# Expert biases seeded into the PSUM banks by ScalarE, and one rstd instruction for two expert tiles

## The chip, the cores and the metric

The kernel runs on one core of a Trainium2 chip. TensorE (PE), VectorE (DVE), ScalarE (ACT), GpSimd (POOL) and SyncE (SP) run side by side and wait for each other by semaphores. Only TensorE, VectorE and ScalarE work on PSUM here. The metric is the device time of one execution in microseconds (us), lower is better.

## The reference

```python
def _L0_ffn_ref(x, W_proj, b_proj, W_gate, W1, b1, ln1_g, ln1_b, W2, b2, ln_g, ln_b):
    capacity = max(int(CAPACITY_FACTOR * N / E), 1)
    x_flat = (jnp.einsum('bsd,de->bse', x, W_proj) + b_proj).reshape(N, d_)
    routing_weights = jax.nn.softmax(x_flat @ W_gate, axis=-1)
    ew, ei = jax.lax.top_k(routing_weights, 1)
    ...
    top_scores, top_idx = jax.lax.top_k(masked, capacity)
    tok = x_flat[top_idx]
    h = jnp.einsum('ecd,edh->ech', tok, W1) + b1[:, None, :]
    h = _layernorm(h, ln1_g[:, None, :], ln1_b[:, None, :])
    h = jax.nn.gelu(h, approximate=False)
    out_e = jnp.einsum('ech,ehd->ecd', h, W2) + b2[:, None, :]
    ...
    final = _layernorm(outputs.reshape(b_, s_, d_), ln_g, ln_b)
    return final
...
    h = _layernorm(x, axis=-1) * (1 + ca) + sa
    x = x + ga * _L0_attn_ref(h, ...)
    h = _layernorm(x, axis=-1) * (1 + cb) + sb
    x = x + gb * _L0_ffn_ref(h, ...)
    return x
```

x has 4 batches of 1024 tokens by 128. The first branch is a state-space mixer. The second sends each token to one of E = 8 experts with a hidden width H = 512; its two biases b1 (8 x 512) and b2 (8 x 128) are what the change touches. Everything is fp32.

## The kernel before

The mixer, the router and the placing of tokens take up to about 138 us. Token rows of 3 x 128 numbers (the projected token, the residual row, the gain row) stand in DRAM as `rows`. The expert stage works through MAX_TILES = 39 tiles of 128 tokens, each of one expert, whose number is read from a small table at run time (`texpi` on ScalarE, `texpr` on TensorE).

A tile t passes these steps; u = t mod RING (3) names its buffers and PSUM banks:

- GpSimd gathers its rows by an indirect DMA (`gather`, L607), five tiles ahead. TensorE transposes the token into bank 4 (`rows_in`, L1506), ScalarE copies it to XT (`copy_xt`, L812).
- `up` (L1516): one 128x512 product, recorded as two matmuls, into bank u. L1520 adds b1 to it: the bias, split into three bf16 parts in three rows, times `ones3`.
- VectorE takes the statistics of the bank (L1212, L1234) and the variance plus epsilon (`ve`, L1243). GpSimd raises it to -1/2 (`rs`, L626, ALU.pow). VectorE normalises the bank into NH (L1222).
- `turn` (L1526): four transposes into bank 3. `gelu` (L820): four activations by ScalarE with the expert's gain and shift; before them it loads the expert's number into a register (L815).
- `down` (L1535): four products, recorded as eight matmuls, into bank 5+u; L1537 adds b2 by another bias product.
- VectorE takes the output's statistics (L1215), subtracts the mean and multiplies by the token's gain row (L1228, FO), and, with the rstd, adds the residual row (L1239). GpSimd scatters the row to the result (`scatter`, L616).

GpSimd's rstd for tile t's hidden rows and tile t-3's output rows is one instruction over two columns, one per tile step: `pow`, gather, scatter, in this order, 42 times with the ends. VectorE's step (`expert_step`) has the fixed order: hidden statistics, output statistics, normalise the tile before, scale the output before, means, finish the output, variance. TensorE's step (`tile_step`) is up(t+2), rows_in(t+3), down(t-1), turn(t). ScalarE's is copy_xt(t+3), gelu(t). All orders are written by hand; nothing is scheduled by a planner. TensorE's and VectorE's loops hold nine tiles (XRING, the gathered rows' buffers), ScalarE's hold three; GpSimd's is unrolled. At each turn of its loop TensorE loads the numbers of the experts into 12 registers.

SyncE loads the expert weights and the bias parts before the stage, and writes the token rows as each batch is projected (L470).

## Time and profile before

| what | value |
|---|---|
| median of 3 runs (lowest, highest) | 287.15 us (286.02, 287.5) |
| the profiled execution | 288.67 us |
| its span in the profile | 286.6 us |
| PE busy | 254.8 us (89%) |
| DVE busy | 216.1 us (75%) |
| ACT busy | 157.8 us (55%) |
| POOL busy | 173.8 us (61%) |
| chain that ended last, on PE | 67% |

Busy shares are means over the whole span; the expert stage, from about 138 us to 280 us, is the part that the change touches. The rows below name the engine, the line, what it writes and reads, and in square brackets how long the engine sat idle before and what released it ("issue" where the profile shows nothing that it waited for). PE's names with `x2` or `x8` are several matmul records merged.

### The profile page before, as it was taken

Reading aid. Unit: us, or ns where it says so; the run is one execution under the profiler, and the core shown is the slowest. Engines: PE = TensorE matmul, PEld = TensorE weight load, DVE = VectorE, ACT = ScalarE, POOL = GpSimd, SP = SyncE. Lnnn points to the kernel's source line nnn. Section 1 sums busy time; section 2 is a strip of 40 time slices with the busy share of each in tenths; the row PEclk is TensorE's granted clock in tenths of the full one; section 3 lists DMA queues with packets and bytes.
Section 4 is the critical chain, followed back from the end, with each engine's and each line's share of the span. In section 5 each row is a group of like instructions: output and inputs, shape, how many; then the busy total and the mean of one; then the engine's idle time right before and its main releaser. Section 6 shows DMA issues by size and latency. Waiting matters only on the chain.

```text
span 286.6 us, 6472 instructions
## 1 busy us (share of the span) xinstructions
PE 254.8 (89%) x1755; PEld 166.5 (58%) x1756; DVE 216.1 (75%) x873; ACT 157.8 (55%) x420; POOL 173.8 (61%) x220
## 2 busy tenths in 40 slices
PE   0998899989989999898999999999999999999640
PEld 0555565689967677554446565655566655566530
DVE  7789996988945999898377877767777777778530
ACT  3669757698513687579134554445454445555410
POOL 6669763000750666410576888888888888886560
PEclk9999999999999999999999999999999999999975
DMA  5940189952929699980232223222222222220000
GB/s 149 243 148 1 34 210 281 269 146 54 239 57 350 190 334 310 286 247 2 69 104 78 74 73 85 83 83 72 73 68 76 84 83 78 73 68 27 19 5 0
DMA packets 47313, 35.29 MB, mean 123 GB/s; under 512 B 4582, under 2 KB 42589, under 8 KB 47162
## 3 DMA queue, kind: packets, MB, share of 16 engines
q1 hardware_dynamic: 42312, 24.71, 31.3%
q0 software_dynamic: 3744, 9.77, 11.9%
q10 hardware_dynamic: 1234, 0.53, 0.8%
q8 instruction: 11, 0.18, 0.3%
q14 instruction: 12, 0.10, 0.1%
HBM read 24.34 MB, written 11.08 MB: 124 GB/s over the span
## 4 chain that ended last, share of the span: by engine, by line
PE 67%; DVE 8%; POOL 6%; DMA 5%; issue 4%; SPq 4%; ACT 3%; POOLq 0%; DVEq 0%; ACTq 0%
PE PS L1535 14%; PE PS L1516 12%; PE PS L1526 8%; PE PS L1520 4%; PE PS L1506 3%; PE PS L1270 3%; DMA BIG<-k_pad 3%; PE PS L1415 2%; PE PS L1411 2%; PE PS L1443 2%; DMA X<-in_L_attn_x_dram 2%; POOL rs L535 2%; PE PS L1537 2%; PE PS L1350 2%; PE PS L1320 2%
## 5 line engine op out<-in xcount | busy, mean ns | idle before, releaser
L820 ACT ACTIVATE V<-PS,gb1T 128x128 f32<-128x128 f32 x156 | 58.6, 456 | 59.5 <-PE PS L1526 58.2
L607 POOL DMA_INDIRECT SBk<-rows,idgi x39 | 41.8, 1072 | 22.8 <-DVE idsi L1186 15.2
L1535 PE MATMUL PS<-BIG,V 128*128 x312 | 47.8, 295 | 0.9 <-DVE Wst L1228 0.9
L616 POOL DMA_INDIRECT out_dram<-Wst,idsi x39 | 39.6, 1017 | 11.1 <-DVE Wst L1239 7.4
L1535 PEld LDWEIGHTS PS<-BIG,V 128*128 128x128 f32 x312 | 44.3, 202 | 3.0 <-issue 1.3
L1222 DVE TENSOR_SCALAR V<-PS,mv,rs 128x512 f32<-128x512 f32 x39 | 31.5, 806 | 18.4 <-POOL rs L626 17.8
L1516 PE MATMUL PS<-BIG,V 128*128 x78 | 40.7, 603 | 2.4 <-issue 1.6
L626 POOL TENSOR_TENSOR rs<-ve,half 128x2 f32<-128x2 f32 x42 | 30.6, 728 | 11.0 <-DVE ve L1243 10.1
L1212 DVE BATCH_NORM_STATS2 st<-PS 128x6 f32<-128x512 f32 x39 | 27.1, 694 | 6.5 <-PE PS L1520 6.0
L1526 PE MATMUL PS<-ident,V 128*128 128x128 f32 x156 | 25.5, 286 | 1.7 <-ACT V L820 1.7
L578 POOL TENSOR_TENSOR Hh<-Hh,outb 128x1024 f32<-128x1024 f32 x4 | 9.5, 2415 | 23.7 <-ACT SBk L733 23.7
L1215 DVE BATCH_NORM_STATS2 st<-PS 128x6 f32<-128x128 f32 x39 | 11.5, 296 | 14.3 <-PE PS L1537 14.1
L1520 PEld LDWEIGHTS PS<-BIG,ones 3*128 3x128 bf16 x39 | 3.5, 90 | 29.0 <-issue 29.0
L1526 PEld LDWEIGHTS PS<-ident,V 128*128 128x128 f32 x156 | 16.4, 140 | 4.4 <-ACT V L820 2.0
L585 POOL TENSOR_TENSOR rs<-ve,half 128x4 f32<-128x4 f32 x8 | 8.1, 1017 | 17.6 <-DVE ve L1062 16.5
L1270 PE MATMUL PS<-MOD,ident 128*128 128x512 f32 x40 | 18.1, 594 | 0.0
L535 POOL TENSOR_TENSOR rs<-ve,half 128x4 f32<-128x4 f32 x16 | 16.6, 1038 | 1.3
L812 ACT COPY V<-PS 128x128 f32<-128x128 f32 x39 | 10.6, 273 | 11.2 <-PE PS L1506 10.8
L688 ACT ACTIVATE NR<-Hh,nb,rs 128x128 f32 (+1 forms) x32 | 13.2, 481 | 6.1 <-DVE nb L889 6.1
L1320 PE MATMUL PS<-inwG,NTt 128*128 128x256 f32 x64 | 15.3, 382 | 0.9 <-ACT NTt L694 0.9
L1320 PEld LDWEIGHTS PS<-inwG,NTt 128*128 128x128 f32 x64 | 12.0, 190 | 6.6 <-ACT NTt L694 3.4
L1315 PE MATMUL PS<-row_in,pick 128*128 128x512 f32 x32 | 15.1, 593 | 0.0
(254 smaller groups left out, 517.6 us busy)
## 6 DMA issues: line engine op xcount, KB each, us to landing
BIG<-k_pad SPq DMA_DIRECT2D x32, 256.0 KB, 5.7
BIG<-in_L_ffn_W_dram SPq DMA_DIRECT2D x1, 2048.0 KB, 9.8
rows<-GL SPq DMA_DIRECT2D x4, 512.0 KB, 4.5
rows<-Hh SPq DMA_DIRECT2D x8, 256.0 KB, 4.6
out_dram<-Hh SPq DMA_DIRECT2D x8, 256.0 KB, 4.4
rows<-U SPq DMA_DIRECT2D x4, 512.0 KB, 4.4
X<-in_L_attn_x_dram SPq DMA_DIRECT2D x3, 512.0 KB, 6.4
Wst<-la_rows SPq DMA_DIRECT2D x1, 1024.0 KB, 5.2
```

Source lines behind the costliest of these rows:

```text
L535: g.tensor_tensor(rs[:, w, h, :], ve[:, w, h, :], half[:, 0:HT], ALU.pow).then_inc(done, 1)
L607: pool.indirect_dma_start(out=XG[:, u, :], out_offset=None, in_=rows, in_offset=bass.IndirectOffsetOnAxis(ap=idgi[:, t:t + 1], axis=0), bo ...
L616: pool.indirect_dma_start(out=out_rows, out_offset=bass.IndirectOffsetOnAxis(ap=idsi[:, t:t + 1], axis=0), in_=FO[:, t % RING, :], in_offs ...
L626: g.tensor_tensor(rs1[:, t % RING, :], ve1[:, t % RING, :], half[:, 0:2], ALU.pow).then_inc(s_rsd1, 1)
L820: a.activation(AT[:, u, k, :], PS[:, 3, P * k:P * k + P], ACT.Gelu, bias=gb1T[:, 1, bass.ds(e, 1), k], scale=gb1T[:, 0, bass.ds(e, 1), k]) ...
L1212: last = v.bn_stats(st1[:, u, 0, :], PS[:, u, :])
L1222: v.tensor_scalar(NH[:, w, :], PS[:, w, :], mv1[:, w, 0, 0:1], rs1[:, w, 0:1], ALU.subtract, ALU.mult).then_inc(s_nh, 1)
L1270: m.matmul(PS[:, bank, :], ident[:], rows, start=True, stop=True)
L1320: last = m.matmul(dst, NTt[:, HT * h + i, :], inwG[:], start=False, stop=True, skip_group_check=True)
L1516: m.matmul(PS[:, u, :], XT[:, u, :], W1s[:, bass.ds(e, 1), :].rearrange("p a h -> p (a h)"), start=True, stop=False)
L1526: last = m.transpose(PS[:, 3, P * k:P * k + P], NH[:, u, P * k:P * k + P], ident[:])
L1535: m.matmul(dst, AT[:, u, k, :], W2s[:, bass.ds(e, 1), k, :].rearrange("p a d -> p (a d)"), start=(k == 0), stop=False)
```

## The change

- **Biases.** SyncE broadcasts b1 to all 128 partitions (B1R, 2 MB, in the room of Z) and b2 (B2R, 0.5 MB, in the room of St), behind its last token rows. From tile 3 on ScalarE copies the expert's b1 row into bank u (`seed_hidden`) and its b2 row into bank 5+u (in `gelu`), and the products of `up` and `down` add onto them; the bias products stay for tiles 0 to 2. The first copy has a register load of its own, the second shares that of `gelu`: ScalarE now loads an expert's number twice per tile.
- **Pairs.** Tiles 1 to 36 go in pairs: VectorE gathers four variances (two hidden, two outputs; the outputs are four and five tiles behind the later hidden tile of the pair) and GpSimd raises them with one instruction. Tile 0 and the last two hidden tiles, and the last six outputs, go singly. There are 25 such rounds in place of 42 steps. VectorE's rounds are unrolled.
- **Buffers.** Twelve gathered rows (XRING) in place of nine, TensorE's loop twelve tiles long with 15 registers, six result rows (FRING) in place of three.

```diff
-XRING = 3 * RING
+XRING = 12
+PAIRED = range(1, MAX_TILES - 3, 2)
+FRING = 6
...
+        hidden_rounds = [(0,)] + [(t, t + 1) for t in PAIRED] + [(MAX_TILES - 2,), (MAX_TILES - 1,)]
+        out_rounds = [(), (), (0,)] + [(t, t + 1) for t in PAIRED[:-2]] + [(t,) for t in range(PAIRED[-2], MAX_TILES)]
...
+            sp.wait_ge(s_tp2, 2 * B)
+            sp.dma_start(B1R.rearrange("p e h -> p (e h)"),
+                         bass.AP(tensor=b1.tensor, offset=0, ap=[[0, P], [1, E * H]])).then_inc(s_bs, 16)
+            sp.dma_start(B2R.rearrange("p e d -> p (e d)"),
+                         bass.AP(tensor=b2.tensor, offset=0, ap=[[0, P], [1, E * D]])).then_inc(s_bs, 16)
...
+            for r in range(len(out_rounds)):
+                at, cols = rstd_columns(r)
+                pool.wait_ge(s_var1, r + 1)
+                g.tensor_tensor(rs1[:, at, cols], ve1[:, at, cols], half[:, cols], ALU.pow).then_inc(s_rsd1, 1)
+                while gathered < min(2 * r + 1 + AHEAD, MAX_TILES):
+                    gather(gathered)
...
+            def seed_hidden(t, u):
+
+                e = act.value_load(texpi[0:1, bass.ds(t, 1)], min_val=0, max_val=E - 1)
+                act.wait_ge(s_nh, t - RING + 1)
+                a.copy(PS[:, u, :], B1R[:, bass.ds(e, 1), :].rearrange("p a h -> p (a h)")).then_inc(s_sh, 1)
+
             def gelu(t, u, first):
                 e = act.value_load(texpi[0:1, bass.ds(t, 1)], min_val=0, max_val=E - 1)
+                if not first:
+                    act.wait_ge(s_fo, t - RING + 1)
+                    a.copy(PS[:, 5 + u, 0:D], B2R[:, bass.ds(e, 1), :].rearrange("p a d -> p (a d)")).then_inc(s_so, 1)
                 act.wait_ge(s_hp, t + 1)
...
                 for u in range(RING):
                     copy_xt(RING * i + u + RING, u, False)
+                    seed_hidden(RING * i + u + RING, u)
                     gelu(RING * i + u, u, False)
...
+                if normed:
+                    hidden_normed(normed[0])
+                if ready:
+                    out_ready(ready[0])
                 if hidden:
...
+                    stats = hidden_stats(hidden[0])
+                if len(ready) == 2:
+                    out_ready(ready[1])
+                if hidden:
+                    last = hidden_means(hidden[0], stats)
+                if len(outs) == 2:
+                    out = out_stats(outs[1])
+                if len(normed) == 2:
+                    hidden_normed(normed[1])
+                if len(outs) == 2:
+                    out = last = out_means(outs[1], out)
+                if len(hidden) == 2:
+                    stats = hidden_stats(hidden[1])
+                if len(outs) == 2:
+                    out_scaled(outs[1], out)
+                if len(hidden) == 2:
+                    last = hidden_means(hidden[1], stats)
+                if hidden or outs:
+                    spread(r, last)
+                for t in next_out:
+                    out = out_means(t, out_stats(t))
+                    out_scaled(t, out)
...
+                if seeded:
+                    pe.wait_ge(s_sh, t - RING + 1)
+                last = m.matmul(PS[:, u, :], XT[:, u, :], W1s[:, bass.ds(e, 1), :].rearrange("p a h -> p (a h)"),
+                                start=not seeded, stop=seeded, skip_group_check=True)
...
+                if not seeded:
+                    last = m.matmul(PS[:, u, :], ones3[:], BR1[:, bass.ds(e, 1), :].rearrange("p a h -> p (a h)"),
+                                    start=False, stop=True, skip_group_check=True)
```

GpSimd in the expert stage, before (`rs<-ve` is the `pow`, `SBk<-rows` a gather, `out_dram<-Wst` a scatter; the first scatter and what follows):

```order
L626 TENSOR_TENSOR rs<-ve,half 128x2 [waits hidden_variance_ready]
L607 DMA SBk<-rows,idgi 128x384 [waits expert_rows_ready]
L616 DMA out_dram<-Wst,idsi 4096x128 [waits expert_rows_ready,shifted_rows_in_result,row_numbers_ready]
L626 TENSOR_TENSOR rs<-ve,half 128x2 [waits hidden_variance_ready]
L607 DMA SBk<-rows,idgi 128x384 [waits expert_rows_ready]
L616 DMA out_dram<-Wst,idsi 4096x128 [waits expert_rows_ready]
```

And now, rounds 2 to 5 (the gathered rows' last four buffers lie in BIG):

```order
L661 TENSOR_TENSOR rs<-ve,half 128x3 [waits hidden_variance_ready]
L641 DMA BIG<-rows,idgi 128x384 x2
L650 DMA out_dram<-Wst,idsi 4096x128 [waits expert_rows_ready,shifted_rows_in_result,row_numbers_ready]
L661 TENSOR_TENSOR rs<-ve,half 128x4 [waits hidden_variance_ready]
L641 DMA BIG<-rows,idgi 128x384 x2
L650 DMA out_dram<-Wst,idsi 4096x128 [waits expert_rows_ready] x2
L661 TENSOR_TENSOR rs<-ve,half 128x4 [waits hidden_variance_ready]
L641 DMA SBk<-rows,idgi 128x384 [waits expert_rows_ready] x2
L650 DMA out_dram<-Wst,idsi 4096x128 [waits expert_rows_ready] x2
```

One `pow` now stands in front of two gathers and two scatters.

ScalarE in its loop, before, the third of three tiles (`V<-PS` COPY is copy_xt, TENSOR_LOAD the load of the expert's number; three more activations follow):

```order
L812 COPY V<-PS 128x128 [waits hidden_ready,gathered_transposed]
L815 ISA
L815 TENSOR_LOAD texpi
L815 ISA x2
L820 ISA [waits expert_out,hidden_transposed]
L820 ACTIVATE V<-PS,gb1T 128x128
```

And now (`PS<-Z` is the seed of b1, `PS<-St` that of b2):

```order
L850 COPY V<-PS 128x128 [waits hidden_ready,gathered_transposed]
L854 ISA
L854 TENSOR_LOAD texpi
L854 ISA x2
L856 ISA [waits hidden_normed]
L856 COPY PS<-Z 128x512
L859 ISA
L859 TENSOR_LOAD texpi
L859 ISA x2
L862 ISA [waits expert_out_scaled]
L862 COPY PS<-St 128x128
L867 ISA [waits expert_out,hidden_transposed]
```

Two copies, two waits and one register load came in between copy_xt and the activations.

VectorE, one step before (BN_STATS and BN_AGGR give means and variances):

```order
L1212 BN_STATS st<-PS 128x6 [waits hidden_ready]
L1215 BN_STATS st<-PS 128x6 [waits expert_out]
L1222 TENSOR_SCALAR V<-PS,mv,rs 128x512 [waits hidden_transposed,hidden_rstd_ready]
L1228 SCALAR_TENSOR_TENSOR Wst<-PS,mv,SBk 128x128 [waits rows_scattered1]
L74 REGISTER_ALU
L1232 MEMSET tick 128x1 [waits dve_steps]
L1234 BN_AGGR mv<-st 128x2 x2
L1239 SCALAR_TENSOR_TENSOR Wst<-Wst,rs,SBk 128x128 [waits expert_out_scaled,hidden_rstd_ready]
L74 REGISTER_ALU
L1243 TENSOR_SCALAR ve<-mv 128x2 [waits dve_steps]
```

And now the first part of a round of two tiles:

```order
L1276 TENSOR_SCALAR V<-PS,mv,rs 128x512 [waits hidden_transposed,hidden_rstd_ready]
L1291 SCALAR_TENSOR_TENSOR Wst<-Wst,rs,BIG 128x128 [waits expert_out_scaled,hidden_rstd_ready]
L1253 BN_STATS st<-PS 128x6 [waits hidden_ready]
L1291 SCALAR_TENSOR_TENSOR Wst<-Wst,rs,SBk 128x128 [waits expert_out_scaled,hidden_rstd_ready]
L1258 MEMSET tick 128x1 [waits dve_steps]
L1259 BN_AGGR mv<-st 128x2
L1263 BN_STATS st<-PS 128x6 [waits expert_out]
L1276 TENSOR_SCALAR V<-PS,mv,rs 128x512 [waits hidden_transposed,hidden_rstd_ready]
L1268 MEMSET tick 128x1 [waits dve_steps]
L1269 BN_AGGR mv<-st 128x2
L1253 BN_STATS st<-PS 128x6 [waits hidden_ready]
L1284 SCALAR_TENSOR_TENSOR Wst<-PS,mv,SBk 128x128 [waits rows_scattered2,dve_steps]
```

Both normalisations and both finished rows of the round before stand ahead of its variance (128x4), which follows the second tile's means.

## Rows read from the trace of the kernel before

**Rows 1.** GpSimd in order of time: start, duration, line, operation, [idle before, releaser].

```profile
139.76 1.00 POOL L607 DMA_INDIRECT SBk<-rows,idgi  x1 [0.31 <-issue]
...
155.93 0.72 POOL L626 TENSOR_TENSOR rs<-ve,half 128x2 f32<-128x2 f32 x1 [1.52 <-DVE ve L1243]
...
162.61 0.72 POOL L626 TENSOR_TENSOR rs<-ve,half 128x2 f32<-128x2 f32 x1
...
206.95 1.07 POOL L607 DMA_INDIRECT SBk<-rows,idgi  x1 [0.19 <-issue]
208.33 1.02 POOL L616 DMA_INDIRECT out_dram<-Wst,idsi  x1 [0.31 <-DVE Wst L1239]
...
256.12 0.72 POOL L626 TENSOR_TENSOR rs<-ve,half 128x2 f32<-128x2 f32 x1
...
267.50 0.71 POOL L626 TENSOR_TENSOR rs<-ve,half 128x2 f32<-128x2 f32 x1 [1.50 <-DVE ve L1243]
...
276.62 0.73 POOL L626 TENSOR_TENSOR rs<-ve,half 128x2 f32<-128x2 f32 x1
```

**Rows 2.** TensorE in order of time; the last projection, then the expert stage.

```profile
123.39 1.19 PE L1443 MATMUL PS<-WPB,NTt 128*128 128x136 f32 x8
...
147.48 0.60 PE L1526 MATMUL PS<-ident,V 128*128 128x128 f32 x4
...
151.35 1.02 PE L1516 MATMUL PS<-BIG,V 128*128 x2
...
154.42 1.02 PE L1516 MATMUL PS<-BIG,V 128*128 x2
...
173.49 1.12 PE L1516 MATMUL PS<-BIG,V 128*128 x2 [0.30 <-issue]
...
204.55 0.39 PE L1520 MATMUL PS<-BIG,ones 3*128 x1
204.87 0.33 PE L1506 MATMUL PS<-ident,SBk 128*128 128x128 f32 x1
...
206.02 0.23 PE L1537 MATMUL PS<-BIG,ones 3*128 x1
```

**Rows 3.** VectorE in order of time, two neighbouring steps.

```profile
202.38 0.27 DVE L1215 BATCH_NORM_STATS2 st<-PS 128x6 f32<-128x128 f32 x1
203.46 0.81 DVE L1222 TENSOR_SCALAR V<-PS,mv,rs 128x512 f32<-128x512 f32 x1 [0.81 <-POOL rs L626]
204.19 0.34 DVE L1228 SCALAR_TENSOR_TENSOR Wst<-PS,mv,SBk 128x128 f32<-128x128 f32 x1
...
204.91 0.16 DVE L1243 TENSOR_SCALAR ve<-mv 128x2 f32<-128x2 f32 x1
204.97 0.70 DVE L1212 BATCH_NORM_STATS2 st<-PS 128x6 f32<-128x512 f32 x1
```

**Rows 4.** Groups by line, all stages: busy, mean ns | idle before.

```profile
L535 POOL TENSOR_TENSOR rs<-ve,half 128x4 f32<-128x4 f32 x16 | 16.6, 1038 | 1.3
...
L749 ACT COPY YS<-PS 128x512 f32<-128x512 f32 x8 | 4.7, 590 | 7.7 <-PE PS L1373 7.7
```

**Rows 5.** ScalarE in order of time: first tiles, and one later copy.

```profile
147.68 0.27 ACT L812 COPY V<-PS 128x128 f32<-128x128 f32 x1 [1.87 <-PE PS L1506]
148.64 1.50 ACT L820 ACTIVATE V<-PS,gb1T 128x128 f32<-128x128 f32 x4 [0.69 <-PE PS L1526]
...
205.31 0.27 ACT L812 COPY V<-PS 128x128 f32<-128x128 f32 x1 [0.54 <-PE PS L1506]
```

**Rows 6.** DMA issues: size and median us from issue to landing.

```profile
BIG<-in_L_ffn_W_dram SPq DMA_DIRECT2D x1, 2048.0 KB, 9.8
...
SBk<-rows,idgi POOLq DMA_INDIRECT x39, 3.2
```

**Rows 7.** Two windows: us, busy per engine (instructions), granted clock, DMA share, GB/s.

```profile
266.00:270.00 4.00, 2.31 (x15) 1.64 (x13) 2.76 (x12) 2.13 (x6) 1.74 (x3) 1.00 0.05 16
270.00:272.00 2.00, 1.08 (x8) 1.08 (x9) 0.44 (x3) 1.12 (x4) 0.91 (x2) 0.88 0.11 37
```

More of the change, by code:

```diff
@@ L372, in adaln_program @@
         s_f = sem("expert_rows_ready")
-        s_sc = [sem(f"rows_scattered{u}") for u in range(RING)]
+        s_sc = [sem(f"rows_scattered{u}") for u in range(FRING)]
         s_hb = sem("biased_rows_ready")
@@ L606, in gather @@
                     pool.wait_ge(s_f, t - XRING + 1)
[L607 removed]
+                pool.indirect_dma_start(out=XG[u], out_offset=None, in_=rows,
                                         in_offset=bass.IndirectOffsetOnAxis(ap=idgi[:, t:t + 1], axis=0),
@@ L616, in scatter @@
                 pool.indirect_dma_start(out=out_rows, out_offset=bass.IndirectOffsetOnAxis(ap=idsi[:, t:t + 1], axis=0),
-                                        in_=FO[:, t % RING, :], in_offset=None,
-                                        bounds_check=last_row, oob_is_err=False).then_inc(s_sc[t % RING], 16)
+                                        in_=FO[:, t % FRING, :], in_offset=None,
+                                        bounds_check=last_row, oob_is_err=False).then_inc(s_sc[t % FRING], 16)
             for t in range(AHEAD):
                 gather(t)
-            for t in range(MAX_TILES + RING + 1):
-                if t < MAX_TILES + RING:
-                    pool.wait_ge(s_var1, t + 1)
-                    g.tensor_tensor(rs1[:, t % RING, :], ve1[:, t % RING, :], half[:, 0:2],
-                                    ALU.pow).then_inc(s_rsd1, 1)
-                if t + AHEAD < MAX_TILES:
-                    gather(t + AHEAD)
-                if t > RING:
-                    scatter(t - RING - 1)
+            gathered, scattered = AHEAD, 0
+            for r in range(len(out_rounds)):
[4 more added lines that the diff above has]
+                    gather(gathered)
+                    gathered += 1
+                ready = sum(len(outs) for outs in out_rounds[:r + 1])
+                last_pairs = r >= len(PAIRED)
+                while scattered < (MAX_TILES if r == len(out_rounds) - 1 else ready - 1 if last_pairs else ready):
+                    scatter(scattered)
+                    scattered += 1
         @block.scalar
@@ L1263, in _ @@
+            for r in range(len(out_rounds) + 1):
+                round_step(r)
         @block.tensor
@@ L1531, in down @@
                 if not first:
-                    pe.wait_ge(s_fo, t - RING + 1)
+                    pe.wait_ge(s_so, t - RING + 1)
                 for k in range(KC):
                     pe.wait_ge(s_a, KC * t + k + 1)
-                    m.matmul(dst, AT[:, u, k, :], W2s[:, bass.ds(e, 1), k, :].rearrange("p a d -> p (a d)"),
-                             start=(k == 0), stop=False)
-                m.matmul(dst, ones3[:], BR2[:, bass.ds(e, 1), :].rearrange("p a d -> p (a d)"),
-                         start=False, stop=True).then_inc(s_o, 1)
+                    last = m.matmul(dst, AT[:, u, k, :], W2s[:, bass.ds(e, 1), k, :].rearrange("p a d -> p (a d)"),
+                                    start=(first and k == 0), stop=(not first and k == KC - 1), skip_group_check=True)
+                if first:
+                    last = m.matmul(dst, ones3[:], BR2[:, bass.ds(e, 1), :].rearrange("p a d -> p (a d)"),
+                                    start=False, stop=True, skip_group_check=True)
+                last.then_inc(s_o, 1)
             def tile_step(t, k, c, e):
```

159 lines of the change are left out of this document (85 added, 74 removed).

## The prediction

> **What bounds the kernel now.** The page's chain of waits lays most of the span on TensorE. I did not stop there, because that chain follows an engine back to itself where nothing else is recorded. I read the instructions in order of time, engine by engine, in the expert stage.
>
> GpSimd first [rows 1]. The `pow` of tiles 4 and 34 start at 155.93 and 256.12: 30 tiles in 100.19 us, 3.34 us each. One tile is `pow` 0.72, pause 0.19, gather 1.07, pause 0.31, scatter 1.02, and 0.03 to the next `pow`: 3.34. So GpSimd has nothing to spare; the pause in front of a scatter is 0.31 whatever the profile names as releaser, and 0.31 also stands between gathers that wait for nobody (139.76). TensorE can go faster: its `up` products start at 151.35 and 154.42, 3.07 apart, while it still has room [rows 2]. Later it is held to 3.34. VectorE's next normalisation starts as soon as `pow` ends, after 0.81 of idling [rows 3]. GpSimd is the bound, TensorE 0.27 behind it.
>
> **What the pairing is worth.** A full round (two tiles) on GpSimd becomes one `pow` of four columns, two gathers, two scatters. A `pow` of 128x4 takes 1.04 in an earlier stage (mean of 16) [rows 4], against 2 x 0.72. The rest from [rows 1]: 0.19 + 1.07, three times 0.31 + 1.00 (the price of the gather at 139.76, which follows another DMA; for scatters a little more, 1.02), 0.03. Sum 6.27 per pair, against 6.68: 0.41 gained. Rounds 3 to 16 are full (two gathers, two scatters), 14 rounds: **5.7 us**. Two bounds: 4 x 1.02 for the DMAs and 1.04 give 6.3; the first `pow` columns at 0.72 would give 5.95 and 10 us, which only a `pow` that doesn't grow with columns could bring.
>
> This holds only if every other chain of a pair is under 6.27. I lay one out, time 0 being the end of a `pow`.
>
> *VectorE.* In [rows 3] an instruction starts 0.08 before the end of the one ahead, and 0.04 after it where it must wait for its result. Up to the variances of the next pair stand: norm 0.73, finished row 0.27, hidden statistics 0.62, finished row 0.27, means 0.15, output statistics 0.22, norm 0.73, means 0.15, statistics 0.62, scaled row 0.27, means 0.30, variance 0.2 (the means like the variance's 0.16, with the waits for their inputs). About 4.65 with the wake-up; `pow` follows, 1.04: 5.7. It leaves 0.6. The next pair's first output is measured and scaled inside that `pow`, about 0.8.
>
> *TensorE.* Per tile it loses the two bias products, 0.39 and 0.23 at most [rows 2], so 3.07 becomes 2.5 to 2.6, 5.2 per pair. By itself that saves nothing: it wasn't the bound. It makes the room that pairing needs.
>
> *ScalarE* gets the seeds. A 128x512 copy takes 0.59 out of PSUM [rows 4], a 128x128 one 0.27 [rows 5]; into PSUM none is recorded. I take the same, and 0.3 to 0.7 as bounds. The four GELUs take 1.50. Engine time per tile: 1.50 + 0.27 + 0.59 + 0.27 = 2.63, under 3.13. What worries me is the register load: there are now two per tile. Copy to first GELU is 0.96 in the one place where nothing else holds it back (147.68 to 148.64; the profile names TensorE's transposes, but they had ended at 148.08) [rows 2, 5]. New loop: `up` 0.95, gathered rows' transpose to ScalarE's copy 0.44 (204.87 to 205.31) [rows 2, 5], load 0.96, seed 0.60, next `up`: 3.0 per tile. That is under 3.13 by little. In a round: norms end at 0.85 and 3.1; seeds end at 1.5 and 4.5; `up` of the second tile ends at 2.6, needed at 3.1; the first tile's GELUs run 2.0 to 3.5, its output is there at 3.8, needed at 4.6. Slack 0.5 to 0.8 at each wait, and a gather issued by 2.6 lands after 3.2 more [rows 6], a tile ahead of need.
>
> The load is what the Trainium skill speaks of too. "DMA: Bandwidth & Descriptors", section Latency and other measured facts, gives a floor of about 0.6 us for a tensor_load; by it the loop would be 2.7 in place of 3.0. That agrees in size with what is left of the 0.96.
>
> **What stands in front.** The bias rows are broadcast by SyncE behind the last token rows, issued at about 125, once the last projection (123.39 to 124.58 [rows 2]) is copied out, and first used near 148. 2 MB of weights landed in 9.8 [rows 6]; 2.5 MB should take some 13. Hidden by 10 us; if that cover went, ScalarE, TensorE and all behind them would wait for it. One more 0.1 us cast on VectorE lies under GpSimd's gathers.
>
> **Ramp.** The `pow` of tile 0 stays where it is. The one of (1,2) waits for tile 2: 149.0. VectorE then has tile 0's output statistics ahead of tile 1's norm, and the first register loads have no cover: tile 1's norm is at 152.1. The `pow` of (3,4) comes at 156.0, as tile 4's did at 155.93; the next round is chain-bound, 5.4: (5,6) at 161.3 against tile 6's 162.61 [rows 1]. **1.3 us gained**, between -0.5 and 2.
>
> **End.** From tile 34's `pow` to the last it was 20.5 (256.12 to 276.62). Now: (33,34) to (35,36) 5.7, which GpSimd no longer bounds; tile 37 4.1 later (the second norm of the pair stands in front of its variance), tile 38 3.1; from there to the last `pow` 9.1 before (267.50 to 276.62) and I take 8.3, without two bias products and the wait for a PSUM bank. Behind the last `pow` stands what stood there, two scatters. 21.2: **0.7 lost**, between 0.5 gained and 2 lost.
>
> Sum: 5.7 + 1.3 - 0.7 = 6.3. The profiled execution took 288.67 (span 286.6 and 2.1 around it): 282.4. It lies 1.5 above the median of 287.15, so 280.8 against that.
>
> **Rivals.**
> *A new wait eats the gain.* The 3.0 loop of ScalarE's load, or VectorE's 5.7 with one late `up` or output, exceeds 6.27. Against it the slacks above, for it that they are under 1 us, that the loads of a loop with register arithmetic weren't seen alone, and that every pair bunches its norms. At 6.6 per round the full rounds bring 1 us: 283.5 to 287.5, likely 285.5.
>
> *ScalarE drains before each load (slower).* If a load began only when the copy ahead of it had ended, the 0.69 between 147.95 and 148.64 would be paid twice per tile: 1.50 + 0.27 + 0.69 + 0.59 + 0.69 + 0.27 = 4.01 against 3.34, 0.67 x 33 tiles = 22: 309. It decides from 0.35 of idling per load ((3.34 - 2.63)/2). Against it: at a loop turn TensorE loads 12 registers between two products with only 0.30 of pause [rows 2], less than 0.69. In the Trainium skill, "Advanced Engine Details and Errata", section Sequencer and Instruction Queues, engine instructions are pushed into a queue and the sequencer goes on to what follows; the 0.30 agrees.
>
> *TensorE's clock falls (slower).* With 5.2 of work in 6.27 the engine idles more. At half clock a pair needs some 10: +1.7 per tile, 340. Against: from 266 to 270 TensorE was busy 2.31 of 4 us and still granted 1.00; it fell only after (0.88 from 270 to 272) [rows 7]. A pair round is at 0.83.
>
> *TensorE was the bound after all.* Then 36 tiles x 0.48 to 0.6 give 17 or more: 270 or below. GpSimd's rows speak against it, unless their spans stretch.
>
> **How the numbers follow.** The plan 0.61; new wait 0.20; drained loads 0.08; clock 0.03; well below (TensorE the bound, or a cheaper `pow`) 0.05; other, slower 0.03. About 0.5% is what a measurement of this kernel can tell from no change: 285.7 and 288.6. Faster: 0.61, 0.05, half of the new wait: 0.76. Same: the other half and a bit: 0.12. Slower: 0.12. Plan alone: 278 to 283. The range takes in the new wait: 277 to 287.
>
> **What would show it.** `pow` of 128x4 near 1.04 and 6.27 from one to the next with GpSimd never idle but for 0.19 and 0.31: the plan. GpSimd idle before `pow`, released by VectorE's variance: the new wait, and VectorE's idling tells whether hidden rows (TensorE, and behind it the seed) or outputs are late. ScalarE's copies 0.7 apart from what follows: drained loads. A granted clock under 1.00 before 255: the clock. I am wrong if two DMAs of a kind in a row cost more than 1.31, or if a seed takes over 0.7.

## The result and the profile after

The changed kernel takes 285.79 us in the median of 20 runs (284.15 to 288.01), against 286.97 for 20 runs of the kernel before: ratio 0.9955, 95% interval 0.9938 to 0.9972. The gain is 0.45%, 1.2 to 1.3 us. I had forecast 280.8 us, a gain of 2.2%; the time lies in the range, but in the place of the rival I had called "a new wait eats the gain". The profiled execution took 286.6 us, with a span of 284.8 (before: 288.67 and 286.6).

GpSimd in order of time, the `pow` instructions of the expert stage after the change, to be laid beside [rows 1]:

```profile
149.42 0.73 POOL L661 TENSOR_TENSOR rs<-ve,half 128x2 f32<-128x2 f32 x1 [1.51 <-DVE ve L1297]
157.60 0.88 POOL L661 TENSOR_TENSOR rs<-ve,half 128x3 f32<-128x3 f32 x1 [4.88 <-DVE ve L1297]
164.71 1.04 POOL L661 TENSOR_TENSOR rs<-ve,half 128x4 f32<-128x4 f32 x1 [2.33 <-DVE ve L1297]
170.98 1.04 POOL L661 TENSOR_TENSOR rs<-ve,half 128x4 f32<-128x4 f32 x1
177.26 1.06 POOL L661 TENSOR_TENSOR rs<-ve,half 128x4 f32<-128x4 f32 x1
183.55 1.05 POOL L661 TENSOR_TENSOR rs<-ve,half 128x4 f32<-128x4 f32 x1
190.19 1.04 POOL L661 TENSOR_TENSOR rs<-ve,half 128x4 f32<-128x4 f32 x1 [0.39 <-DVE ve L1297]
...
221.60 1.04 POOL L661 TENSOR_TENSOR rs<-ve,half 128x4 f32<-128x4 f32 x1
228.50 1.04 POOL L661 TENSOR_TENSOR rs<-ve,half 128x4 f32<-128x4 f32 x1 [0.64 <-DVE ve L1297]
...
253.60 1.06 POOL L661 TENSOR_TENSOR rs<-ve,half 128x4 f32<-128x4 f32 x1
...
274.94 0.57 POOL L661 TENSOR_TENSOR rs<-ve,half 128x1 f32<-128x1 f32 x1
```

The steady state is what the plan said: 164.71 to 170.98, 177.26, 183.55: 6.27 to 6.29 per pair, `pow` of four columns 1.04 to 1.06, no idling in front of it. Three things are not. The rows of (3,4) and (5,6) come late, at 157.60 and 164.71. Two full rounds start 0.39 and 0.64 late, at 190.19 and 228.50; in both VectorE's variance releases the `pow`. And all of it starts 0.63 later than before (tile 0's `pow` at 146.08 against 145.45).

So I count from tile 0's `pow` (its rstd, in the words of the expectations). Four places cut the stage into three legs: tile 0; (7,8), which is tile 8 where `pow` is single; (33,34), or tile 34; and the last `pow`. My prediction, cut in the same way, said 22.1 (161.3 and one round of 6.27, less 145.45), 81.5 (13 rounds) and 21.2, together 124.8.

| kernel (profiled execution) | tile 0 to (7,8) | to (33,34) | to the last | sum | median us | ratio to before |
|---|---|---|---|---|---|---|
| before | 23.86 | 86.81 | 20.50 | 131.17 | 286.97 | |
| predicted | 22.1 | 81.5 | 21.2 | 124.8 | 280.8 | |
| after | 24.90 | 82.62 | 21.34 | 128.86 | 285.79 | 0.9955 |

The row of the kernel before comes from an execution of 288.67, 1.7 above the median. TensorE's clock fell in it in the middle of the end leg, behind a wait of 1.73 at 270.92 for ScalarE's activations, and its last two `down` took 1.81 and 1.89, where at 264.25 and a clock of 1.00 one took 1.16:

```profile
272.00:274.00 2.00, 2.00 (x10) 1.66 (x10) 0.52 (x4) 1.25 (x4) 0.84 (x1) 0.50 0.06 19
274.00:276.00 2.00, 1.42 (x8) 1.16 (x7) 1.09 (x9) 0.00 (x0) 1.16 (x2) 0.77 0.00 0
```

(The granted clock is the number behind POOL's busy time and count.) Such a fall made the end leg 1.0 longer in one of the kernels below, so without it the 20.50 would be some 19.5, an estimate, and the legs' gain of 2.3 some 1.3, near that of the medians.

The end leg is right to 0.1. Missing are 2.8 in the ramp and 1.1 in the middle. TensorE shows both. First the ramp (in order of time, with the idle time before an instruction and its releaser):

```profile
150.10 1.12 PE L1597 MATMUL PS<-BIG,V 128*128 x2 [1.39 <-ACT PS L856]
151.06 0.27 PE L1584 MATMUL PS<-ident,SBk 128*128 128x128 f32 x1
151.17 1.06 PE L1618 MATMUL PS<-BIG,V 128*128 x8
152.16 0.23 PE L1621 MATMUL PS<-BIG,ones 3*128 x1
154.10 0.66 PE L1609 MATMUL PS<-ident,V 128*128 128x128 f32 x4 [1.71 <-DVE V L1276]
155.00 1.35 PE L1597 MATMUL PS<-BIG,V 128*128 x2 [0.25 <-ACT PS L856]
156.15 0.42 PE L1584 MATMUL PS<-ident,SBk 128*128 128x128 f32 x1
156.36 1.92 PE L1618 MATMUL PS<-BIG,V 128*128 x8
```

TensorE waits 1.39 for the first seed (tile 3) and 1.71 for tile 1's normalised rows. After that the same eight products of `down` take 1.92 in place of 1.06. The windows say why:

```profile
154.00:156.00 2.00, 1.65 (x6) 0.85 (x7) 1.52 (x5) 1.67 (x5) 0.00 (x0) 0.94 0.13 42
156.00:158.00 2.00, 2.00 (x10) 1.83 (x8) 1.05 (x4) 1.28 (x4) 0.40 (x1) 0.50 0.00 0
158.00:160.00 2.00, 2.00 (x9) 1.28 (x8) 1.39 (x5) 0.41 (x2) 1.55 (x2) 0.71 0.00 0
160.00:162.00 2.00, 2.00 (x13) 1.47 (x12) 1.28 (x6) 1.84 (x6) 1.65 (x2) 1.00 0.48 121
```

Before, TensorE was busy without a break from 150 to 162 at 1.00. What stands ahead of the two waits: ScalarE's first register load has no cover (0.61 idle by "issue" before the seed), and VectorE stands for 3.09 at tile 0's output, in front of tile 1's norm.

```profile
149.23 0.59 ACT L856 COPY PS<-Z 128x512 f32 x1 [0.61 <-issue]
...
152.42 0.30 DVE L1263 BATCH_NORM_STATS2 st<-PS 128x6 f32<-128x128 f32 x1 [3.09 <-PE PS L1621]
...
153.24 0.80 DVE L1276 TENSOR_SCALAR V<-PS,mv,rs 128x512 f32<-128x512 f32 x1
```

And the middle, TensorE at the two turns of its loop, where it reads the experts of the next 12 tiles into 15 registers:

```profile
187.69 1.12 PE L1597 MATMUL PS<-BIG,V 128*128 x2 [1.54 <-issue]
...
226.00 1.12 PE L1597 MATMUL PS<-BIG,V 128*128 x2 [1.79 <-issue]
```

The kernel before had three such turns, with 12 registers. [rows 2] has only the one with 0.30; at the third the pause was 0.55 (233.46), and this is the second:

```profile
203.50 1.12 PE L1516 MATMUL PS<-BIG,V 128*128 x2 [0.63 <-issue]
```

ScalarE's groups by line, all stages, answer the question I had worried about most. The seed of 128x512 takes 0.591 in the mean, as the copy out of PSUM in [rows 4], and most of its idle time is a wait for the normalised rows, not for a load:

```profile
L856 ACT COPY PS<-Z 128x512 f32 x36 | 21.3, 591 | 15.0 <-DVE V L1276 9.8
L867 ACT ACTIVATE V<-PS,gb1T 128x128 f32<-128x128 f32 x156 | 58.7, 457 | 6.4 <-PE PS L1609 6.0
```

### The profile page after: what moved, and what is told of

Read it like the earlier page. It is cut to its first block, busy times and chain, and to the rows that moved or that the text cites. A ratio compares the mean times of both kernels' runs of the same rounds, so it can differ in the third digit from the quotient of the medians.

```text
span 284.8 us, 6510 instructions
## 1 busy us (share of the span) xinstructions
PE 238.7 (84%) x1683; PEld 163.8 (58%) x1684; DVE 217.4 (76%) x893; ACT 187.7 (66%) x492; POOL 164.8 (58%) x203
## 4 chain that ended last, share of the span: by engine, by line
PE 33%; POOL 29%; issue 11%; DVE 10%; DMA 5%; ACT 4%; SPq 4%; POOLq 0%; ACTq 0%; DVEq 0%
POOL out_dram L650 9%; POOL rs L661 6%; POOL SBk L641 5%; PE PS L1597 5%; POOL BIG L641 4%; PE PS L1348 3%; PE PS L1618 3%; DMA BIG<-k_pad 3%; PE PS L1493 3%; PE PS L1489 2%; PE PS L1521 2%; DMA X<-in_L_attn_x_dram 2%; POOL rs L569 2%; PE PS L1428 2%; PE PS L1441 2%
## 5 line engine op out<-in xcount | busy, mean ns | idle before, releaser
L1597 PE MATMUL PS<-BIG,V 128*128 x78 | 43.7, 642 | 12.4 <-ACT PS L856 5.3
L1618 PEld LDWEIGHTS PS<-BIG,V 128*128 128x128 f32 x312 | 42.9, 193 | 14.6 <-issue 12.4
L1618 PE MATMUL PS<-BIG,V 128*128 x312 | 48.8, 297 | 0.9 <-ACT V L867 0.9
L641 POOL DMA_INDIRECT SBk<-rows,idgi x27 | 28.4, 1051 | 21.8 <-DVE idsi L1236 15.2
L856 ACT COPY PS<-Z 128x512 f32 x36 | 21.3, 591 | 15.0 <-DVE V L1276 9.8
L661 POOL TENSOR_TENSOR rs<-ve,half 128x4 f32<-128x4 f32 (+3 forms) x25 | 22.7, 907 | 14.4 <-DVE ve L1297 14.1
L1609 PE MATMUL PS<-ident,V 128*128 128x128 f32 x156 | 24.5, 280 | 5.1 <-DVE V L1276 3.1
L1597 PEld LDWEIGHTS PS<-BIG,V 128*128 128x128 f32 x78 | 11.6, 188 | 21.1 <-issue 21.0
L1609 PEld LDWEIGHTS PS<-ident,V 128*128 128x128 f32 x156 | 17.9, 143 | 7.4 <-DVE V L1276 5.2
```

What stands on the lines that cost most here:

```text
L641: pool.indirect_dma_start(out=XG[u], out_offset=None, in_=rows, in_offset=bass.IndirectOffsetOnAxis(ap=idgi[:, t:t + 1], axis=0), bounds_c ...
L661: g.tensor_tensor(rs1[:, at, cols], ve1[:, at, cols], half[:, cols], ALU.pow).then_inc(s_rsd1, 1)
L1597: last = m.matmul(PS[:, u, :], XT[:, u, :], W1s[:, bass.ds(e, 1), :].rearrange("p a h -> p (a h)"), start=not seeded, stop=seeded, skip_gr ...
L1609: last = m.transpose(PS[:, 3, P * k:P * k + P], NH[:, u, P * k:P * k + P], ident[:])
L1618: last = m.matmul(dst, AT[:, u, k, :], W2s[:, bass.ds(e, 1), k, :].rearrange("p a d -> p (a d)"), start=(first and k == 0), stop=(not firs ...
```

## The experiments

My theory after the result: the plan is right in its rates; the ramp is late by two exposed waits of TensorE and by the fallen clock behind them, the middle by two loop turns that were hidden as long as TensorE ran ahead. The rivals: that pairing itself is held up by a chain; that seeds and their loads cost the time; that GpSimd was not the bound. Every ratio below is to runs of the kernel before made beside those of the experiment; their medians were 287.18 to 288.06, so two experiments are better compared by their ratios than by their medians.

### The two halves apart

Pairs alone: seeds, their waits and the broadcast out, bias products back.

```diff
-                seeded = not isinstance(t, int) or t >= RING
+                seeded = False
...
-                seed_hidden(RING + u, u)
```

> Half of the change: one rstd instruction for two tiles, with the bias products kept on TensorE, no seeds on ScalarE and no broadcast of the biases. TensorE then needs 3.07 us per tile (6.14 a pair, plus the wait for a PSUM bank to come free in front of a product that seeds it) against GpSimd's 6.27. Theory A: the seeds were needed to make room; without them the pair round is held by a chain through TensorE of 6.5 to 6.7 us, GpSimd idles before the rstd, released by VectorE, and the time is that of the kernel before or up to 1% above (287 to 290). Theory B: pairing by itself brings its 0.41 a pair, the seeds only cost in the ramp (register loads of ScalarE in front of the first seeds); rounds of 6.28, a ramp without a fallen clock, and a time of 281 to 283.5.

Measured: 289.43 us, ratio 1.0067 (1.0039 to 1.0095). Legs 24.30, 83.78, 24.57.

Seeds alone, put on the kernel before:

```diff
-                m.matmul(PS[:, u, :], ones3[:], BR1[:, bass.ds(e, 1), :].rearrange("p a h -> p (a h)"),
-                         start=False, stop=True).then_inc(s_h, 1)
...
+                    seed_hidden(RING * i + u + RING, u)
```

> The other half: the kernel before with ScalarE seeding the banks in place of the bias products, and one rstd instruction per tile as before. Theory A: GpSimd is the bound, 3.34 us a tile, so TensorE's 0.5 us less per tile brings nothing in the steady stretch; the ramp loses 0 to 3 us as in the changed kernel, and the time is 286.5 to 290. Theory B: TensorE was the bound, the tiles then come 2.9 apart and the time is 270 to 275.

Measured: 286.50 us, ratio 0.9969 (0.9946 to 0.9992). Legs 24.62, 86.91, 17.44: the middle stays at 3.34 per tile, so GpSimd was the bound there, and TensorE's 0.5 us per tile bought nothing in it.

The halves divide the work by leg. In the middle pairs bring 86.81 - 83.78 = 3.0 without seeds and 86.91 - 82.62 = 4.3 with them. In the end, where no gathers are left, the seeds bring 20.50 - 17.44 = 3.1 alone and 24.57 - 21.34 = 3.2 in pairs. Some 1.0 of each is clock: in the two executions without seeds it fell inside the end leg (with pairs alone 0.55 and 0.60 from 272 to 276), in the two with seeds it didn't. About 2 is left for the seeds, and whether they also made the fall rarer these four executions can't tell. Pairs cost 3.9 with the clock up in both (21.34 against 17.44) and 4.1 with it fallen in both. I put that down to this: behind (33,34) both tiles are still to be normalised, behind a single 34 only one is.

In the ramp each half costs something, the seeds 0.76 with the clock at 1.00, the pairs 0.44 with a fallen clock (0.68 and 0.50 from 152 to 156, behind a single wait of 1.72). Pairs without seeds are slower than the kernel before although their steady rounds are 6.27 to 6.36: neither theory of mine for that kernel was right, since both judged it by the rate alone. Their loop turns, with pauses of 1.01 and 1.29, make the rounds 0.87 and 1.00 late. With seeds alone pauses of 0.85 to 1.08 make none late.

### The loop turns

```diff
-            with nc.tensor.Fori(1, MAX_TILES // XRING) as c:
-                e = experts(XRING // RING * c, "loop")
+            for c in range(MAX_TILES // XRING):
...
+                ahead = experts(*ahead) if ahead else None
```

> The changed kernel with TensorE's expert loop written out and each load of its 15 registers issued one step earlier, behind the transpose of gathered rows and ahead of the down products of the last tile of a set of 12, where up products run meanwhile. Theory A: the 1.54 and 1.79 us in which TensorE stands before up of tiles 15 and 27 (and 1.20 before 39's set) are register load plus branch, exposed since TensorE works no longer ahead of the others; GpSimd's two idle times of 0.39 and 0.64 us before the rstd that start at 190.2 and 228.5 go, and the time is 1.0 us lower (0.35%), up to 1.5. Theory B: GpSimd is held up there by something else that comes round with the set of 12 (its own loop, VectorE's); then TensorE's pause goes and the idle times of 0.39 and 0.64 stay.

Measured: 284.88 us, ratio 0.9908 (0.9877 to 0.9938), legs 23.33, 81.65, 21.12. The middle leg is 13 x 6.28: both late rounds are gone, as theory A said (0.97). The ramp was 1.6 shorter too, with the same two waits (1.35 and 1.72) and the clock at 1.00; that is the clock, below.

The same unrolled code with the loads left in place:

> The changed kernel with TensorE's expert loop written out, the loads of 15 registers where they were (in front of the first up of a set of 12). It tells load from branch. Theory A, the load is the cost: TensorE's pauses in front of up of tiles 15 and 27 stay above 1.0 us (1.54 and 1.79 before), GpSimd's idle times of 0.4 to 0.6 there stay, the time is the changed kernel's. Theory B, the branch is: the pauses fall under 0.6 us and the idle times go, as with the loads moved ahead; 1 us less.

Measured: 285.11 us, ratio 0.9913 (0.9876 to 0.9951), legs 24.87, 81.77, 21.05. By the time it can't be told from the version with moved loads. Neither theory held as stated. Here TensorE's two turns are

```profile
187.50 1.12 PE L1597 MATMUL PS<-BIG,V 128*128 x2 [1.21 <-issue]
...
225.22 1.12 PE L1597 MATMUL PS<-BIG,V 128*128 x2 [1.20 <-issue]
```

so the load is the larger part of the pause (1.2), and the turn of the loop with its register arithmetic is 0.33 to 0.59 on top. But GpSimd's two rounds are 6.34 and 6.35, 0.06 late. With seeds and pairs together there is a slack of about 1.15: pauses of 1.20, 1.54 and 1.79 made the round 0.06, 0.36 and 0.62 late. The load fills the slack, the loop turn exceeds it. The Trainium skill has both pieces. "DMA: Bandwidth & Descriptors", section Latency and other measured facts, has a floor of 0.6 for a tensor_load; 0.61 is what ScalarE's uncovered load of one register shows, and 1.2 is this one of 15. "Advanced Engine Details and Errata", section Control Flow Timing, has 0.05 to 0.11 for a branch; the 0.33 to 0.59 seen here for branch, register arithmetic and whatever else a turn brings are more, and which part they belong to I did not separate.

### The ramp and the clock

Products into a free bank that nobody reads, in front of the two waits; three each in the first kernel, one each in the second:

```diff
+                if isinstance(t, int) and t == 3:
+                    fill(7, spare, 3)
...
+                if isinstance(t, int) and t == 1:
+                    fill(7, spare, 3)
```

> The changed kernel with six products of 128x512 that nobody reads, into the PSUM bank that is free: three in front of TensorE's wait for the seed of tile 3, three in front of its wait for tile 1's normalised hidden rows. Theory A: the ramp is late because TensorE stands still twice there (1.39 us before tile 3's up, 1.71 before tile 1's turn), after which its granted clock is 0.50 to 0.94 from 154 to 158 us and down products take 1.92 in place of 1.06. Kept busy, it is granted 1.00 throughout, the rstd of tiles 3 and 4 starts 1 to 1.5 us earlier, that of 5 and 6 too, and the time is 1 to 1.5 us (0.4 to 0.5%) under the changed kernel's. Theory B: the order of the waits alone makes the ramp late (a register load in front of each first seed, VectorE's wait for tile 0's output); then the clock may be 1.00 but both rstd start within 0.3 us of where they do now, and the time is the changed kernel's.

Measured: 286.83 us, ratio 0.9998 (0.9972 to 1.0024), legs 25.28, 83.50, 21.36. The clock stayed at 1.00 from 150 to 162, but the `pow` of (3,4) came 12.77 behind tile 0's, against 11.52 in the changed kernel. I had dosed it wrong: three products of about 0.95 each are longer than the waits of 1.39 and 1.71 that they stand in. The clock also fell at the second loop turn, behind a pause of 1.82 (0.94, 0.50 and 0.71 from 224 to 230), and that round is 1.32 late. The theory's clock came true and its time didn't; the run doesn't decide.

> The changed kernel with one product of 128x512 that nobody reads (0.95 us or a little more) at each of the two places of the ramp where TensorE stands still for 1.39 and 1.71 us, in place of the three that came to more than the pause. Theory A (the fallen clock is a cost of the ramp): the granted clock is 1.00 from 150 to 162 us, the rstd of (5,6) starts 17.0 to 17.3 us behind tile 0's as in the executions in which the clock didn't fall (18.6 in the one where it did), the mean granted clock of most runs is 0.979 or more, and the median is 0.7 to 1.2 us under the changed kernel's. Theory B: the clock falls by something other than these two pauses (the loop turns of TensorE, the stages ahead); then mean clock and median are the changed kernel's.

Measured: 284.39 us, ratio 0.9901 (0.9868 to 0.9934), legs 23.25, 83.65, 21.31. The rstd of (5,6) starts 16.98 behind tile 0's, the clock is 1.00 throughout the ramp, and all six runs have a mean granted clock of 0.979 or more. Theory A, with a gain of 1.4 over the changed kernel by the medians and 1.5 by the ratios, more than the 0.7 to 1.2 that I expected; the two intervals only just don't meet. (Its middle leg is 1.0 longer: the clock fell at the second loop turn, 0.56 and 0.59 from 224 to 228, and that round is 1.53 late.)

That the clock, not the order of the work, makes up the 1.6 is shown best by a pair of executions of the same ramp. The kernel with a single end (below) has the changed kernel's instructions in the ramp. Its TensorE in order of time, and one window:

```profile
152.32 1.12 PE L1601 MATMUL PS<-BIG,V 128*128 x2 [1.36 <-ACT PS L860]
...
156.31 0.66 PE L1613 MATMUL PS<-ident,V 128*128 128x128 f32 x4 [1.71 <-DVE V L1280]
157.22 1.12 PE L1601 MATMUL PS<-BIG,V 128*128 x2 [0.25 <-ACT PS L860]
158.18 0.27 PE L1588 MATMUL PS<-ident,SBk 128*128 128x128 f32 x1
158.28 1.06 PE L1622 MATMUL PS<-BIG,V 128*128 x8
```

```profile
158.00:160.00 2.00, 2.00 (x16) 1.52 (x14) 1.47 (x7) 1.39 (x4) 0.42 (x1) 1.00 0.00 0
```

The same waits of 1.36 and 1.71, and `down` takes 1.06 at a granted clock of 1.00. In this execution (5,6) came 17.06 behind tile 0's rstd, in the profiled one of the changed kernel 18.63: 1.57 for one fall to half speed (0.50 is 1.2 GHz, 1.00 is 2.4). The unrolled pair above says the same: with waits of 1.35 and 1.72 in both, the ramp was 23.33 where the clock stayed and 24.87 where it fell (0.89, 0.50 and 0.76 from 154 to 160).

Over its 20 runs, 10 of the changed kernel have a mean granted clock of 0.975 or less, and their mean span is 284.5; five have 0.979 or more, with 282.8. Of the 54 runs of the kernel before that were made beside the experiments none is under 0.976. With the change falls are more frequent or longer. The mean doesn't say where: the changed kernel's profiled execution, with its fall in the ramp, has 0.977, and the one with a single end, whose ramp kept its clock, 0.974.

Nor does it take two waits. The wait of 1.71 or 1.72 for tile 1's rows stands in the ramp of six profiled executions, and in four of them the clock fell behind it; in two of these four (pairs alone, and the late seeds below) the wait for the first seed is not there. The wait of 1.35 to 1.39 for the first seed stands in seven ramps. Nothing fell directly behind it, and nothing at all in the three where it is the only wait (seeds alone, and the first tiles single with and without moved loads).

### The first tiles single

(The gathers' count and the table of outputs follow this line.)

```diff
-PAIRED = range(1, MAX_TILES - 3, 2)
+PAIRED = range(5, MAX_TILES - 3, 2)
```

> The changed kernel with tiles 1 to 4 single and pairs from (5,6) on. Theory A: in the ramp GpSimd is idle, so a pair saves nothing there; it makes tile 1's normalised rows wait for tile 2's statistics, and TensorE stands still behind them. Singles bring the rstd of (5,6) from 18.6 us behind tile 0's to 16 to 17.2 us behind it (17.2 is tile 6's place in the kernel before), the granted clock stays at 1.00 from 150 to 162, and the time falls by 1.5 to 2.5 us. Theory B: the register loads and seeds in front of tiles 3 to 5 are what makes the ramp late; then (5,6) comes no earlier than 18.0 and the time falls by under 0.7 us.

Measured: 283.41 us, ratio 0.9857 (0.9809 to 0.9904), legs 22.10, 82.70, 21.28. The rstd of (5,6) starts 16.92 behind tile 0's, the clock is 1.00 throughout the ramp. Theory A: 2.4 under the changed kernel by the medians, 2.8 by the ratios. Of the 2.8 by which the ramp leg is shorter, 1.6 is the clock. The other 1.2 is not the chain up to (5,6), which comes only 0.14 earlier than in the paired ramp that kept its clock (16.92 against 17.06). It is the round behind it, 5.18 in place of 6.28: one scatter fewer stands in it, done before in a round of a single tile, where GpSimd had time. TensorE's wait of 1.71 for tile 1's rows is gone; the 1.35 for the first seed is still there.

The bias products kept for the hidden rows of tiles 3 to 5:

```diff
-                seeded = not isinstance(t, int) or t >= RING
+                seeded = not isinstance(t, int) or t >= 2 * RING
```

> The changed kernel with the bias products kept for the hidden rows of tiles 3 to 5, seeds from tile 6 on. Theory A (pairs make the ramp late): the rstd of (3,4) and (5,6) start within 0.4 us of where they stand now behind tile 0's (11.5 and 18.6 us), and the time is the changed kernel's. Theory B (the exposed register loads and seeds of tiles 3 to 5 do): TensorE's 1.39 us before up of tile 3 go, (5,6) starts 17.2 to 17.9 behind tile 0's, and the time is 0.7 to 1.4 us lower. Pairs with no seeds at all had 18.0 there, and seeds with no pairs 17.9 for tile 6, so I lean to half of each.

Measured: 285.29 us, ratio 0.9900 (0.9857 to 0.9942), legs 24.45, 83.50, 21.40. The ratio leans to theory B, the places don't decide ((3,4) 11.17 and (5,6) 18.18 behind tile 0's): TensorE's wait for the first seed is gone and the one of 1.72 is left, and the clock fell behind it (0.75, 0.50 and 0.90 from 154 to 160). It fell again at the second loop turn. The two combinations below decide.

### The end single

```diff
-PAIRED = range(1, MAX_TILES - 3, 2)
+PAIRED = range(1, MAX_TILES - 4, 2)
...
+        out_rounds += [(last_pair - 2, last_pair - 1)] + [(t,) for t in range(last_pair, MAX_TILES)]
```

> The changed kernel with pairs up to (33,34) only: the rstd of the hidden rows of 35, 36, 37 and 38 are single again, as those of the output rows from 33 on (31 and 32 still share one). Gathers end in the round of (33,34), so GpSimd has room behind it. Theory A: in the end phase pairing has nothing to save and only bunches: two tiles' statistics must be there before either is normalised, which TensorE and ScalarE then wait for. With seeds alone the stretch from the rstd of tile 34 to the last took 17.4 us, with both 21.3, in the kernel before 20.5, with pairs alone 24.6. Singles bring 2 to 3.5 us of the 3.9: from the rstd of (33,34) to the last 18 to 19.5, and the time 0.7 to 1.2% under the changed kernel's (about 283). Theory B: the end phase is long because of the lag of output rows behind hidden rows, which stays two rounds; then the stretch stays at 21 and so does the time.

Measured: 287.05 us, ratio 0.9965 (0.9933 to 0.9997), legs 23.34, 83.31, 21.42. No gain in the end leg, and theory A falls; the stretch stayed at 21 as theory B had it, which doesn't show that the lag of the outputs is the reason. (The middle leg is longer by a fall of the clock at the first loop turn, 0.81, 0.50 and 0.83 from 188 to 194.) GpSimd:

```profile
254.98 1.07 POOL L665 TENSOR_TENSOR rs<-ve,half 128x4 f32<-128x4 f32 x1
259.66 0.88 POOL L665 TENSOR_TENSOR rs<-ve,half 128x3 f32<-128x3 f32 x1 [1.03 <-DVE ve L1301]
263.49 0.72 POOL L665 TENSOR_TENSOR rs<-ve,half 128x2 f32<-128x2 f32 x1
266.43 0.71 POOL L665 TENSOR_TENSOR rs<-ve,half 128x2 f32<-128x2 f32 x1 [1.00 <-DVE ve L1301]
...
276.40 0.57 POOL L665 TENSOR_TENSOR rs<-ve,half 128x1 f32<-128x1 f32 x1
```

My comparison with the seeds-alone kernel was unfair: its 17.44 start from a state in which tile 33 is already normalised. What a pair saves in GpSimd's rounds it seems to owe at the last pair, wherever that stands; no run shows that by itself. Here a single round waits for scatters (no idling before 263.49), and the next takes 2.94, where such rounds of the kernel before are 2.45 apart.

### Together

All four edits; then the first tiles single with moved loads, ends in pairs; then that with the late seeds.

> All four put together: register loads of TensorE moved a step ahead (which brought 1.1 us in the late rounds and 1.6 in the ramp by the trace), pairs from (5,6) to (33,34) only, bias products for tiles 3 to 5. If the causes are separate: late rounds -1.1, ramp -1.5 to -2.5 (the moved loads' gain there is the same one), end -2 to -3.5, together 5 to 7 us under the changed kernel: 279 to 281, 2.0 to 2.8% under the kernel before. If they share a cause (one late arrival that all of them repair), it brings no more than the best of them alone, 283.

> The changed kernel with the two repairs that helped: tiles 1 to 4 single, pairs from (5,6) to (35,36), and TensorE's register loads moved a step ahead. The version with these two, bias products for tiles 3 to 5 and single tiles at the end took 281.0 us of span, 283.0 in the median. If neither the late seeds nor the single end brought anything (the stretch behind the last full round was 21.3 with it and 21.3 without), this one is as fast: 282.5 to 283.5. If the bias products for tiles 3 to 5 are worth their 0.6 us, it is that much slower than the next kernel.

> The one before with the bias products kept for the hidden rows of tiles 3 to 5. Against the one before it prices the seeds in the ramp: 0 to 0.7 us less by the start of the rstd of (7,8) behind tile 0's. Against the version with single tiles at the end it prices the end: the same within 0.3 us by the trace, as the stretch from the rstd of (33,34) to the last was 21.3 in both.

| kernel | legs | sum | median us | ratio to before (95%) |
|---|---|---|---|---|
| all four | 21.39, 81.65, 21.30 | 124.34 | 283.02 | 0.9829 (0.9788 to 0.9871) |
| single start, moved loads | 22.10, 81.66, 22.28 | 126.04 | 283.79 | 0.9867 (0.9830 to 0.9904) |
| the same, late seeds | 21.39, 81.61, 21.28 | 124.28 | 282.33 | 0.9820 (0.9788 to 0.9851) |

My expectation for all four, 5 to 7 under the changed kernel, was too high: it is 2.8 under by the medians, 3.6 by the ratios and 4.5 by the legs. The end that I had put at 2 to 3.5 brought nothing, and the clock's 1.6 in the ramp can be had only once. By the legs what is left adds up: 2.8 for the single start with the clock, 1.0 for the loop turns, 0.7 for the late seeds. The late seeds are worth 0.71 in the ramp (22.10 to 21.39); the single end is worth nothing (21.30 against 21.28). (The second kernel's end leg is 1.0 longer by a clock of 0.55 and 0.60 from 266 to 270, behind the wait of 1.73 that every one of these kernels has there.) The last kernel, 1.8% under the kernel before and some 1.4% under the change (0.9820 against 0.9955), has the lowest time, and can't be told from the one with all four edits. In its ramp TensorE has no wait left up to 161:

```profile
149.42 0.39 PE L1605 MATMUL PS<-BIG,ones 3*128 x1
149.74 0.33 PE L1587 MATMUL PS<-ident,SBk 128*128 128x128 f32 x1
149.90 1.16 PE L1621 MATMUL PS<-BIG,V 128*128 x8
150.99 0.22 PE L1624 MATMUL PS<-BIG,ones 3*128 x1
151.14 0.66 PE L1612 MATMUL PS<-ident,V 128*128 128x128 f32 x4
151.63 1.02 PE L1600 MATMUL PS<-BIG,V 128*128 x2
```

Its three legs sum to 124.28, where the plan had 124.8 for the changed kernel. Most of the gain that I forecast exists, 5.2 of 6.3 by the ratio; the changed kernel doesn't reach it.

## Why the prediction was wrong, point by point

**GpSimd as the bound, and the rate: right.** 6.28 per pair against 6.27, `pow` 1.04, two DMAs in a row 1.31 apart. Seeds alone left the middle at 3.34 per tile. The rival "TensorE was the bound after all" is refuted by that run.

**Seeds and their loads: right in the steady state.** 0.59 and 0.27, as taken. "ScalarE drains before each load" is refuted: where it waits for nobody its gaps before the seeds are 0.15 to 0.47, most of them 0.15 to 0.20, and only the first, uncovered one is 0.61; the rounds keep their 6.28.

**The middle: 1.1 too low.** The step that failed stands under a rival: "at a loop turn TensorE loads 12 registers between two products with only 0.30 of pause". I used that row to show that loads are cheap. It was the smallest of three, beside 0.63 and 0.55 in the same trace. They showed that TensorE, ahead of the others and with room in front of it, had a cover for its loads. The change takes this cover away: already with seeds alone, and the same 12 registers, the pauses are 0.85 to 1.08. It also makes the load three registers longer. I had written slacks for a plain round and none for the round with a loop turn in it. The pause there is 1.54 and 1.79, the slack about 1.15.

**The ramp: 2.8 too low, the largest miss.** Two parts. (a) The chain, 1.2, a term sized too short: without a fallen clock (5,6) comes 17.06 behind tile 0's rstd where I had 15.85. The pair rule makes tile 1's rows wait for tile 2's variance, and VectorE's fixed order then puts tile 0's output, not yet there, in front of tile 1's norm. I had named both and sized them short: (3,4) came 11.25 after tile 0, not 10.55, and the round behind it was 5.81, where I wrote 5.4 and added 5.3. That alone would have left the ramp within its bounds (17.06 against tile 6's 17.16 before: 0.1 gained, where I gave 0.5 lost to 2 gained). (b) The clock, 1.6 when it falls, which the sum had at nothing. I had given a falling clock 0.03 and thought of it as a state of the whole stage, 340 us. It happened as a local and occasional event, behind the one exposed wait of 1.71, and it took the ramp out of its bounds. My evidence against it, busy 2.31 of 4 us and still 1.00 in [rows 7], is one stretch of one execution, and in the four us behind those rows the same trace had 0.50 and 0.77.

**The end: 21.3 for 21.2, in part by luck.** The steps were 5.37, 3.97, 2.95 and 9.05 where I had 5.7, 4.1, 3.1 and 8.3: errors that cancel. And the price was hidden in my sum: seeds bring about 2 there and pairs cost about 4. What I called 0.7 lost was counted from 20.5, which held the fallen clock; from some 19.5 it is 1.8 lost, and so a part of what the median fell short.

**The shift of 0.63 in front of the stage.** Tile 0's rstd starts between 145.07 and 148.33 in the thirteen profiled executions of kernels with the change or a half of it, with nothing different in front that orders them. In the latest one the clock stood at 0.91 in the mean from 60 to 80, long before the stage; in the others it was 1.00 up to it. For the rest it is a spread of executions whose cause is open.

The likelihoods: the rival that gave 285.5 was right in its number and in its sign of recognition (GpSimd idle before `pow`, released by the variance), not in its place. It put the wait into every round; it was in four of them.

## What to carry to other kernels

A pause that is small in the trace may be small because the engine runs ahead. Before relying on such a row after a change that removes the lead, ask for the whole cost of what stands there; here a load and a loop turn were 0.30 to 0.63 when covered (12 registers) and 1.5 to 1.9 when not (15). And read every place of the kind: there were three, and I took the smallest.

A merge that saves work on the bound engine belongs only where that engine is the bound. In the ramp GpSimd was idle, and the pair only delayed the first tile of two and moved a scatter into a full round; single steps at the start brought 2.4 us by the medians, 2.8 by the legs, 1.6 of it as clock. At the end single steps brought nothing, so the rule doesn't by itself say what they are worth.

If a change puts a wait in front of TensorE that the kernel before didn't have, as long as the 1.5 to 1.9 us here, count a fall of its clock behind it as a term with a chance of its own (here four of six in the ramp, at 1.6 us). Look for such falls in the trace of the kernel before as well: one of 1.0 us in its end leg was taken for the kernel's own time.

## What was unexpected of the hardware

The same instructions with the same waits of TensorE (1.35 to 1.39 and 1.71 to 1.72) were followed by a granted clock of 0.50 in two executions and of 1.00 in two others. One useless product of 128x512 in each wait kept it at 1.00 in the profiled run and brought 1.4 us; three brought nothing, as they were longer than the waits. At the loop turns it is the same. Of twelve pauses of 1.52 to 1.91 four were followed by a fall: 1.55 in the kernel with a single end, 1.81 in the one with late seeds, 1.82 and 1.91 in the ones with three and one useless products. The other eight, in the same and in other kernels, kept 1.00, and one of them was 1.91 too. With a fall the round was 0.5 to 1.5 late. At the end all 14 profiled executions have a wait of 1.73 to 1.78, and three fell behind it. No pause of these stretches that was 1.39 or shorter had a fall behind it. With moved loads the pause at the turn was 0.67 to 0.93, and none of these fell.
